# Causal attention over 1024 positions: the two heads of a pair in one pass, with tiles of TensorE's columns and rows

## The diff under test

Both heads of a pair go through the 12 chunks together, head 0 with its rounded queries in partitions 0 to 63 and head 1 in 64 to 127 (the host swaps the projection's columns for head 1).

- Weighted values: two matmuls with 64 columns of weights each, one for each head, into the two halves of one bank's partitions. The columns of ones are gone.
- Row scores: the contraction is 64 rows of each head (rounded parts only, before 128 with the rest of the queries), so that the two heads lie in two row tiles; one bank for each head, at most 512 columns in a step, 12 steps for a pair; rows 4 to 7 get their maximum from two parts. The maxima of both heads are turned by one transpose.
- Sums: GpSimd adds the exponentials of the chunks of a half into `acc`, and a product with ones of 64 columns, one for each head and half, gives the sums.
- VectorE takes a reciprocal of 128x512 in place of ScalarE's logarithm and exponential; ScalarE copies the rounded queries in place of GpSimd.
- Projections, values, output products, sums and transposes of the neighbouring pairs are placed between the chunks (`service`); queries, keys and values are held twice for that, and loads are reordered. The layout of some tiles in memory changes for space.

```diff
...
+junk, rsum = lsq, rstd
...
+v = sb("v", [P, 2, NB, P])
+mz = sb("mz", [P, NB, AUG])
+parts = sb("parts", [P, NB // 2, 2, 2])
+akl = [[sb(f"akl{q}{j}", [AUG, T], F32R) for j in range(2)] for q in range(2)]
...
+ADDED = [sum(kb > 0 for _, kb, _ in CHUNKS[:c + 1]) for c in range(NCH)]
+NADD = ADDED[-1]
+ROWS = [(n, k) for n in range(NB) for k in range(0, (n + 1) * P, HALF)]
+NR = len(ROWS)
+AT = {2: ROWS[0:1], 3: ROWS[1:3], 4: ROWS[3:5]} | {c: [ROWS[c]] for c in range(5, NCH)}
+def hi(j):
+    return rows(j)
+def lo(j):
+    return rows(1 - j)
...
     def attn(s):
+        def pair(it):
+            for c in range(NCH):
+                b, kb, q0 = CHUNKS[c]
+                if kb == 0:
+                    continue
+                at = q0 - b * HALF
+                for j in range(2):
+                    to = acc[:, b, j, at:HALF]
+                    new = aprobs[:, c % 3, j, 0:HALF - at]
+                    pool.wait_ge(ap_done[j], it * NCH + c + 1)
+                    if kb == 1:
+                        pool.wait_ge(asum_done[b], it)
+                        old = aprobs[:, (c - 1) % 3, j, :]
+                        if at:
+                            nc.gpsimd.tensor_tensor(acc[:, b, j, 0:at], old[:, 0:at], ones[:, 0:at], ALU.mult)
+                        nc.gpsimd.tensor_tensor(to, old[:, at:HALF], new, ALU.add).then_inc(acc_done[j], 1)
+                    else:
+                        pool.wait_ge(acc_done[j], it * NADD + ADDED[c] - 1)
+                        nc.gpsimd.tensor_tensor(to, to, new, ALU.add).then_inc(acc_done[j], 1)
         with pool.Fori(0, APAIRS) as p:
...
+            pair(s * APAIRS + p)
...
+        def row_scores(g, q, step):
+            n, k = step
+            r = ROWS.index(step)
+            kn = min(HALF, (n + 1) * P - k)
+            if r == 0 or n == 4:
+                pe.wait_ge(alo_done, g * 4 + (2 if r == 0 else 4))
+            pe.wait_ge(amax_done, g * NR + r)
+            diag = k + kn == (n + 1) * P
+            for j in range(2):
+                last = mm(psum[:, 2 + j, 0:kn], aqq[q][j][hi(j), n * P:(n + 1) * P], akk[q][j][hi(j), k:k + kn],
+                          start=True, stop=not diag, skip_group_check=True)
+            if diag:
+                for j in range(2):
+                    last = mm(psum[:, 2 + j, kn - P:kn], ident16[:, :], mask16[:, 0:P], start=False,
+                              stop=True, skip_group_check=True)
+            last.then_inc(asmax_done, 1)
...
+        def scores(it, q, c, j, first=False):
             b, kb, q0 = CHUNKS[c]
             qn = (b + 1) * HALF - q0
             if kb == 0:
...
+                pe.wait_ge(aqm_done, it * 4 + 2 * b + 2)
+                pe.wait_ge(arow_done, it * 2 + b + 1)
             if not first:
...
+                pe.wait_ge(ap_done[j], it * NCH + c)
+            to = psum[:, 4 + j, 0:qn]
...
+            last = mm(to, akl[q][j][:, kb * P:(kb + 1) * P], aqm[q][j][:, q0:q0 + qn], start=False,
                       stop=not diag, skip_group_check=True)
             if diag:
...
+                last = mm(psum[:, 4 + j, 0:P], ident16[:, :], mask16[:, P:2 * P],
                           start=False, stop=True, skip_group_check=True)
...
+        def weighted(it, q, c):
...
+            for j in range(2):
+                last = mm(psum[rows(j), 6 + b, q0 - b * HALF:HALF], v[:, q, kb, rows(j)],
+                          aprobs[:, c % 3, j, 0:qn], start=(kb == 0), stop=end, skip_group_check=True)
+            last.then_inc(apv_done, 1)
+        def summed(it, b, free):
+            pe.wait_ge(*free)
+            for j in range(2):
+                pe.wait_ge(acc_done[j], it * NADD + (ADDED[3] if b == 0 else NADD))
+            for j in range(2):
+                last = mm(psum[rows(j), b, :], ones[:, 0:D], acc[:, b, j, :], start=True, stop=True,
+                          skip_group_check=True)
+            last.then_inc(asum_done[b], 1)
...
+        def pair(it, q, first=False, last=False):
+            def service(c):
+                g = it + 1
+                if c == 0:
+                    turn_maxima(it, 1, 0, (avcopy_done, it * 2 + 1))
+                    if not last:
+                        project(g, 1 - q, 0, 0, 1, (avcopy_done, it * 2 + 2))
+                if c == 1:
+                    if not last:
+                        project(g, 1 - q, 1, 0, 0, (arow_done, it * 2 + 2))
+                    if not first:
+                        summed(it - 1, 1, (avcopy_done, it * 2 + 2) if last else (alo_done, g * 4 + 1))
+                if c == 2 and not last:
+                    project(g, 1 - q, 0, 1, 0, (alo_done, g * 4 + 2))
+                if c == 3 and not last:
+                    project(g, 1 - q, 1, 1, 1, (alo_done, g * 4 + 1) if first else (arc_done, it * 2))
+                if c == 4 and not first:
+                    output(it - 1, 0, (arow_done, it * 2 + 2) if last else (alo_done, g * 4 + 3))
+                if c == 5 and not first:
+                    output(it - 1, 1, (arc_done, it * 2) if last else (alo_done, g * 4 + 4))
+                if c == 6:
+                    summed(it, 0, (alo_done, g * 4 + 3) if first else (att_done, it * 2 - 1))
+                if c == 7 and not last:
+                    turn_maxima(g, 0, 1, (alo_done, g * 4 + 4) if first else (att_done, it * 2))
+                if c == 8 and not last:
+                    values(g, 0, 0, (arc_done, it * 2 + 1))
+                if c == 9 and not last:
+                    values(g, 1, 1, (arow_done, g * 2 + 1))
+            for c in range(NCH):
+                for j in range(2):
+                    if c + 1 < NCH:
+                        scores(it, q, c + 1, j)
+                    elif not last:
+                        scores(it + 1, 1 - q, 0, j)
+                service(c)
+                steps = [] if last else AT.get(c, [])
+                if len(steps) > 1:
+                    row_scores(it + 1, 1 - q, steps[0])
+                weighted(it, q, c)
+                if steps:
+                    row_scores(it + 1, 1 - q, steps[-1])
...
+        for step in ROWS:
+            row_scores(it, 0, step)
+        turn_maxima(it, 0, 1, (alo_done, it * 4 + 4))
+        for j in range(2):
+            scores(it, 0, 0, j, first=True)
+        pair(it, 0, first=True)
+        with pe.Fori(0, APAIRS // 2 - 1) as p:
+            for i in range(2):
+                pair(s * APAIRS + p * 2 + (1 + i), 1 - i)
+        it = s * APAIRS + (APAIRS - 1)
+        pair(it, 1, last=True)
...
+        def keys(g, q, j, b, bank):
+            k = g * 4 + 2 * b + j + 1
+            act.wait_ge(aqk_done, k)
+            for to in (akk[q][j][hi(j), half(b)], akk[q][j][lo(j), half(b)]):
+                last = fn(to, psum[lo(j), bank, :], ACT.Identity, bias=awq[j][lo(j), P:P + 1])
             last.then_inc(akh_done, 1)
...
+            act.wait_ge(aqh_done, k)
+            fn(aqm[q][j][0:D, half(b)], aqq[q][j][hi(j), half(b)].bitcast(F32), ACT.Copy).then_inc(aqm_done, 1)
+        def maxima(g, q, b, bank):
             act.wait_ge(arowt_done, g * 2 + b + 1)
...
+            for j in range(2):
+                last = fn(aqm[q][j][D:AUG, half(b)], psum[D:AUG, bank, :], ACT.Copy)
+            last.then_inc(arow_done, 1)
+        def weights(it, q, c, j, cols, first=False):
             b, kb, q0 = CHUNKS[c]
             qn = (b + 1) * HALF - q0
...
+            if c == 0 and j == 0:
+                act.wait_ge(acol_in[q], cols)
+            act.wait_ge(ast_done[j], it * NCH + c + 1)
+            if not first or c > 2:
+                act.wait_ge(apv_done, it * NCH + c - 2)
+                k = c - 3 + (CHUNKS[c - 3][1] == 0)
+                act.wait_ge(acc_done[j], it * NADD + (ADDED[k] if k >= 0 else ADDED[k] - NADD))
+            fn(aprobs[:, c % 3, j, 0:qn], psum[:, 4 + j, 0:qn], ACT.Exp, bias=acol[:, q, j, kb:kb + 1],
+               scale=D ** -0.5).then_inc(ap_done[j], 1)
...
+        def pair(it, q, cols, first=False, last=False):
+            for c in range(NCH):
+                for j in range(2):
+                    if c + 1 < NCH:
+                        weights(it, q, c + 1, j, cols, first)
+                    elif not last:
+                        weights(it + 1, 1 - q, 0, j, cols)
+                if c == 0:
+                    maxima(it, q, 1, 0)
                 if not last:
...
+                    if c < 4:
+                        keys(it + 1, 1 - q, (0, 1, 0, 1)[c], c // 2, (1, 0, 0, 1)[c])
+                    if c == 7:
+                        maxima(it + 1, 1 - q, 0, 1)
         it = s * APAIRS
+        for b in range(2):
+            for j in range(2):
+                keys(it, 0, j, b, j)
+        maxima(it, 0, 0, 1)
+        half_pairs = s * (APAIRS // 2)
         for j in range(2):
...
+        def parts_of(g, q, j, b, bank):
+            k = g * 4 + 2 * b + j + 1
+            if b == 0:
+                dve.wait_ge(awq_in[j], g * 16 + 16)
+            dve.wait_ge(aqk_done, k)
```

(138 more changed lines are left out.)

266 lines of the change are left out of this document (67 added, 199 removed).

## The computation

```python
x = x + 0.5 * _ffn_ref(_layernorm(x), ...)      # two layers: windowed attention, 8 heads, window 64, and a gated MLP
x = x + _attn_ref(_layernorm(x), W_qkv, b_qkv, W_out, b_out)
x = x + 0.5 * _ffn_ref(_layernorm(x), ...)

def _attn_ref(X, W_qkv, b_qkv, W_out, b_out):   # B, L, E, H, D = 4, 1024, 128, 16, 64
    qkv = (X @ W_qkv + b_qkv).reshape(b, l, H, 3, D)
    Q, K, V = (qkv[..., 0, :], qkv[..., 1, :], qkv[..., 2, :])
    alibi = slopes[:, None, None] * -abs(idx[None, :] - idx[:, None])     # -inf where the key is later
    scores = einsum('bqhd,bkhd->bhqk', Q, K) / sqrt(D) + alibi
    attn = einsum('bhqk,bkhd->bqhd', softmax(scores), V)
    return attn.reshape(b, l, H * D) @ W_out + b_out
```

## Baseline

| | us |
|---|---|
| median of 3 runs | 3411.74 |
| lowest and highest | 3408.17, 3414.51 |
| profiled execution, own time | 3403.39 |
| its span in the profile | 3401.6 |
| TensorE matmul busy | 2993.3 (88%) |
| VectorE busy | 2065.1 (61%) |
| ScalarE busy | 2050.6 (60%) |
| GpSimd busy | 768.2 (23%) |

### Its profile

One profiled execution on the slowest core, in us unless ns is written; L12 is line 12 of the kernel. 1 busy time (PEld: TensorE's weight loads), 2 busy tenths in 40 slices (PEclk: granted clock), 3 DMA queues, 4 the chain that ended last, 5 costly groups with the idle time before them and its releaser, 6 DMA issues.

```text
span 3401.6 us, 57502 instructions
## 1 busy us (share of the span) xinstructions
PE 2993.3 (88%) x19008; PEld 1899.6 (56%) x19136; DVE 2065.1 (61%) x3824; ACT 2050.6 (60%) x5037; POOL 768.2 (23%) x652
## 2 busy tenths in 40 slices
PE   6888999889888899988988889998898879999888
PEld 4554555466555555555655555555565545555555
DVE  6665555567665555556766555555667655555566
ACT  5664555567666465656766555555676655555666
POOL 3321101233332111123343110112324310101332
PEclk9999999899899999989989999998998999999899
DMA  2000011000000010000000010100000000110000
GB/s 102 1 1 26 24 32 33 2 1 2 31 1 1 26 33 25 30 2 1 1 30 1 1 32 27 32 24 1 1 2 31 1 4 29 33 31 19 1 1 7
DMA packets 45861, 57.99 MB, mean 17 GB/s; under 512 B 13776, under 2 KB 34896, under 8 KB 45392
## 3 DMA queue, kind: packets, MB, share of 16 engines
q1 hardware_dynamic: 45648, 55.21, 5.3%
HBM read 53.09 MB, written 2.10 MB: 16 GB/s over the span
## 4 chain that ended last, share of the span: by engine, by line
PE 59%; ACT 16%; DVE 14%; issue 9%; POOL 1%; ACTq 0%; DVEq 0%; DMA 0%; SPq 0%
PE psum L591 13%; PE psum L546 5%; ACT psum L745 5%; PE psum L403 4%; PE psum L572 4%; PE psum L370 3%; PE psum L574 3%; PE psum L444 3%; PE psum L454 3%; PE psum L385 3%; PE psum L343 2%; PE psum L317 2%; PE psum L445 2%; PE psum L319 2%; PE psum L318 2%
## 5 line engine op out<-in xcount | busy, mean ns | idle before, releaser
L833 ACT ACTIVATE aprobs<-psum,acol 128x512 f32<-128x512 f32 (+3 forms) x768 | 442.8, 581 | 579.0 <-PE psum L577 387.0
L591 PE MATMUL psum<-aprobs,v 128*128 128x512 f32 (+3 forms) x1536 | 664.3, 514 | 41.7 <-ACT aprobs L833 41.3
L1134 DVE CUSTOM_DVE_ANT_0 junk<-psum,arow 128x128 f32<-128x128 f32 (+7 forms) x512 | 387.5, 758 | 463.8 <-PE psum L548 463.6
L246 POOL TENSOR_TENSOR rot<-rot,tsin 128x512 f32<-128x512 f32 x256 | 327.9, 1281 | 767.6 <-DVE tsin L954 767.6
L274 POOL TENSOR_TENSOR aqm<-aqq,ones 64x512 fp32r<-64x512 f32 x128 | 162.3, 1268 | 1425.8 <-DVE aqq L1107 1425.8
L572 PE MATMUL psum<-aqq,akk 128*128 128x512 f32 (+3 forms) x768 | 483.4, 629 | 0.0
L745 ACT ACTIVATE psum<-psum,negm 128x128 f32<-128x128 f32 x1024 | 355.6, 360 | 81.5 <-DVE negm L965 81.2
L255 POOL TENSOR_TENSOR rot<-rot,rn 128x512 f32<-128x512 f32 x256 | 267.8, 1067 | 247.0 <-ACT rn L730 246.5
L403 PE MATMUL psum<-pt,vw 64*128 64x128 f32 x2048 | 281.1, 283 | 21.8 <-ACT pt L750 21.8
L591 PEld LDWEIGHTS psum<-aprobs,v 128*128 128x128 f32 x1536 | 242.2, 196 | 82.8 <-ACT aprobs L833 49.8
L546 PE MATMUL psum<-akk,aqq 128*128 128x512 f32 (+3 forms) x768 | 249.4, 380 | 42.8 <-DVE mz L1134 34.1
(11 more groups left out here) (125 smaller groups left out, 6087.1 us busy)
## 6 DMA issues: line engine op xcount, KB each, us to landing
arow<-a_rows SPq DMA_DIRECT2D x64, 512.0 KB, 3.9
awq<-a_proj SPq DMA_DIRECT2D x64, 64.5 KB, 1.9
xn<-xt SPq DMA_DIRECT2D x5, 512.0 KB, 3.4
tab<-tables SPq DMA_DIRECT2D x2, 1024.0 KB, 8.5
awv<-a_val SPq DMA_DIRECT2D x32, 64.0 KB, 1.9
abv<-a_bv SPq DMA_DIRECT2D x32, 64.0 KB, 3.9
awo<-a_out SPq DMA_DIRECT2D x32, 64.0 KB, 1.8
out<-x SPq DMA_DIRECT2D x4, 512.0 KB, 2.7
```

Of the source, the lines that this page charges most:

```text
L246: nc.gpsimd.tensor_tensor(r, r, tsin[:, i, :], ALU.add).then_inc((addq_done, addk_done)[i], 1)
L591: mm(psum[:, 6 + b, q0 - b * HALF:HALF], v[j][:, kb, :], aprobs[:, c % 3, 0:qn], start=(kb == 0), stop=end, skip_group_check=True).then_in ...
L833: fn(aprobs[:, c % 3, 0:qn], psum[:, 4 + c % 2, 0:qn], ACT.Exp, bias=acol[:, j, kb:kb + 1], scale=D ** -0.5).then_inc(ap_done, 1)
L1134: nc.vector.tensor_tensor_reduce(junk[:, n % 2, 0:kn], psum[:, bank:bank + 2, :].rearrange("p a c -> p (a c)")[:, 0:kn] if n >= 4 else psu ...
```

## Expected

TensorE set the pace before; after its saving the limit moves, with VectorE expected to bound the first four chunks, 41 us a pair. 3412 - 144 (32 pairs) + 40 (starts) - 10 (last pairs) gives about 3300 us, range 3150 to 3430.

## On the chip

Slower: a run takes 3.4% more time than it did.

| | before | after |
|---|---|---|
| median, us | 3412.43 | 3528.34 |
| lowest and highest, us | 3408.17, 3414.51 | 3520.9, 3533.41 |
| ratio, 95% interval | | 1.034, [1.0316, 1.0363] |
| span of the profile, us | 3401.6 | 3529.9 |
| mean granted clock | 0.959 | 0.91 |

A forecast was written before the change was run, and what follows sets the result against it.

The forecast's parts named there:

- the row maxima: VectorE in the loop: 24 row maxima in place of 16 add about 2 us to some 26 us a pair.
- the strongest way to the other side: Reciprocals take many passes, ScalarE's keys wait, then the exponentials: a pair of 47 us, about 3490 us; slower had 0.18.
- the reciprocals had no row: VectorE's two reciprocals were unpriced: a plain pass of 512 columns took 0.69 us, a division may need several.
- TensorE's saving: Weighted values and row scores in two tiles: perfect overlap saves 14 us a pair, 9 kept, leaving some 36 us.
- the loop's limit: Loop over pairs: the limit moves, VectorE sets the pace in the first four chunks; 41 us a pair, 4.5 saved.
- Ahead of the first pair: Row scores stand alone for both heads, 12 steps of about 2 us for 8 of about 1.3: 10 us, four times lost.
- The last pair: End of each sequence's loop: having no row scores, it gives 2 to 3 us back each time.
- GpSimd's sums: GpSimd gets 7,400 columns at 1.27 us per 512, about 18 us a pair; the three weight buffers wait for it.

## Afterwards

### Why the prediction was wrong

It forecast 3300 us, faster, and the kernel took 3528.3 us, slower by 116 us.

**The main cause.** VectorE's reciprocal of 128x512 takes 3.35 us, and there are two in every pair of heads. With a plain copy of 0.68 us in their place the kernel took 3394 us, 129 us less against the kernel before than the change as made, and with the inverse made by ScalarE's logarithm and exponential, nothing left out, 3398 us. So this term alone is more than the whole loss. VectorE's busy time rose from 26 to 32 us a pair, no more than the 6.7 us of the two divisions; the row maxima, for which the forecast had 2 us more, took 11.9 us a pair and before 12.2. The prediction knew that a division might need several passes and that it stood ahead of the query parts, but no passes of it went into its sum; it named it as the strongest way to the other side, with 47 us a pair. A pair took 48.0. The way was not quite the one named, which ran over ScalarE's keys and exponentials: ScalarE did wait 2.37 us for the query part, but TensorE's longest wait, 2.64 us, was for the row maximum. The prediction also said that the reciprocals had no row. At their size they had none, but the kernel before has small ones in its feed-forward stages, at 174 ns for four columns:

```profile
L972 DVE RECIPROCAL rsums<-sums 128x4 f32<-128x4 f32 x256 | 44.6, 174 | 81.4 <-ACT psum L745 71.2
```

So few columns do not price 512. The Trainium skill, in "VectorE: DVE Perf Modes", section "First, the fixed hardware budget", says that a reciprocal runs an iterated divide with a repeat count of 8. The trace agrees that it is no plain pass: 3.35 us beside 0.69, a factor of 4.9 here.

**TensorE's saving was about half of the forecast.** The forecast kept 9 us a pair, from 45 to 36. In 250 us the weighted values fell from 113.5 to 56.6 us, or, at 45.5 and 47.9 us a pair, from 20.6 to 10.8 us; the row scores from 41.8 to 29.3 us, 7.6 to 5.6 a pair; the new sum products take 11.9 us, 2.3 a pair. That would be 9.5 us less, but these durations overlap, before most of all, and overstate it. The engine's own busy time counts the overlap once: 190.1 of 200 us before, 43.3 us a pair; and 184.7 of 200 us with zero-weight matmuls filling two waits of each pair (more on this below), likewise at full clock, 42.8 us a pair, of which the added matmuls are some 4.6. That leaves some 38 us, an estimate from these numbers: 5 us a pair saved. The change as made, in part at the lower clock, has 169.8 of 200 us, 40.8 a pair. The Trainium skill, in "TensorEngine Tiling (Array Packing)", section "Theoretical Speedup", puts two tiles at up to 2 times; by the weighted values the trace agrees, 20.6 over 10.8 being 1.9; the row scores gained far less.

**The step that failed is the loop's limit.** The forecast took 41 us a pair, with VectorE setting the pace in the first four chunks. That VectorE does so is right, but its price was far too small: 48.0 us a pair were measured. TensorE takes its work in order, and the row scores have one bank for each head, so each step of row scores waits for VectorE's last maximum, and whatever VectorE does before that maximum stops all the matmuls behind it. In 200 us of the loop TensorE waited 29.2 us for VectorE, 7 us a pair, where the kernel before waited 2.4 us for VectorE and 6.7 for ScalarE. With the early division alone replaced by a copy, the one among the next pair's projections, the loops of the four sequences together became 65 us shorter, and 55 more with the other; each was one run. So neither place alone makes the loss.

**A cost that was not in the sum is the clock.** The kernel before had 1.00 granted in the loop. TensorE came out of the waits of 2.6 and 1.5 us in chunk 3 at its lower level and stayed there for some 5 us, 512-column matmuls of 0.40 us taking 0.63, once in every pair. With zero-weight matmuls in both waits and the reciprocals kept, the granted clock was 1.00 again and the kernel took 3474 us: 48 of the 116 us are the low clock in the loop. It comes in part from the division: from first to last exponential of the first sequence the clock was 0.91, and 0.94 with copies in place of both reciprocals. The two sums of 129 and 48 therefore overlap and must not be added. Filling only the first wait changed nothing clear (3512 us), as 2.05 us of the second were left. The Trainium skill, in "TensorE: Matmul & The Clock Gate", section "HAM oscillation — how this bites in real kernels", describes a loop whose waits, there for DMA, send the engine back to the low clock every time round; this loop does the same with waits for VectorE.

**Ahead of the first pair** the forecast was 10 us a sequence lost; the first exponential came 14.1 us later. The forecast's own terms, 12 steps of 2 us in place of 8 of 1.3, give 13.6 and not 10, but that this is near 14.1 is luck. From the first row scores to the first exponential it was 20.6 us before and 29.2 after, so the row scores lost 8.6; the other 6 us are the projections of both heads, which now stand ahead of the first row scores (9.7 us in place of 3.6) and had no term. The steps run as a strict exchange of the two engines: TensorE waits for the maxima, VectorE for the scores. The granted clock of this stretch was 0.60, before 0.76. With the steps by turns in two sets of banks, on top of the inverse by ScalarE, the stretch from the first projection to the first exponential fell from 38.4 to 28.3 us, and the kernel took 3339 us, 58 less; 40 of these 58 are that stretch.

**The last pair** was to give 2 to 3 us back. The two ends of the loop did more than that, in both directions. The first pair took 7.3 us more than before, the last, up to its last exponential, 12.2 us less. From the last exponential to the last addition it took 3.2 us more in the first sequence and 1.6 to 3.5 in the others, with a reciprocal of 3.36 us in that chain.

**GpSimd's sums** were feared and are innocent: 1.27 us a pass of 512 columns as foreseen, 20 of 50 us busy, and no wait of TensorE for them in the loop.

**What stays open.** With the division gone a pair takes 43.8 us, not 41. The wait of 2.07 us for the row maximum behind the fourth projection's parts, and the low clock after it, are seen there; their share was not measured apart, and no run gave the row scores inside the loop a second set of banks. What makes the first pair of a sequence 7.3 us longer is open too.

With the inverse on ScalarE and two sets of banks ahead of the first pair, and the rest of the change kept, the kernel took 0.9806 of the time before, [0.979, 0.9822]: the rest of the change is a gain, which a slow operation on the engine next in line and an unbuffered start had more than eaten up.

### What to carry to other kernels

When a change takes work off the engine that sets the pace, price every operation that it puts on the next one, and one that has no row of its size in the trace goes into the sum at several times a plain pass (the division took 4.9 here). Then ask which waits of the first engine stand behind it. Waits that come back in every turn of a loop, here 2.6 and 1.5 us, can cost the clock behind them as well. Work that is hidden inside a loop stands alone ahead of it: count all of it there, the projections too; two buffers for it gave 10 us a sequence here. To price what an engine saves, take its busy time over a stretch, and not the sum of durations that overlap.

### What the hardware showed that was not expected

- VectorE's reciprocal from PSUM, float32, 128x512: 3.35 us, where add, multiply or copy of the same tile took 0.68 to 0.69 us.
- Row tiles gave much less than column tiles. At the upper level a step of row scores, two float32r matmuls of 64 rows and 512 columns side by side, took 0.43 us from its start to the next group's, while plain float32r matmuls of 512 columns follow each other every 0.23 us: hardly better than one after the other. The rows, of the kernel with both waits filled:

```profile
459.99 0.51 PE L583 MATMUL psum<-akk,aqq 64*128 64x512 f32 x2 [0.58 <-DVE mz L1204]
460.42 0.49 PE L611 MATMUL psum<-aqq,akk 128*128 128x512 f32 x1
460.76 0.39 PE L613 MATMUL psum<-aqm,akl 96*128 96x512 f32 x1
460.99 0.39 PE L611 MATMUL psum<-aqq,akk 128*128 128x512 f32 x1
```

  Whether that is a cost of changing the shape of tiles or of starting them was not tried.
- ScalarE's logarithm and exponential together, 0.59 and 0.63 us, are 2.7 times quicker than VectorE's one reciprocal of the same tile.
